# A decoder block on eight cores: the values' weights behind the root's turn, x0's turn behind head 4's, and another order of the first loads

### Which function is being tuned?

```python
# x: (4, 256, 128), ctx_512: (4, 1601, 64), all float32
x = x + attn(layernorm(x), w_qkv, w_out, head_scales)      # 8 heads of 16, causal
x = x + xattn(layernorm(x), ctx_512, ctx_512, Wq, bq, Wk, bk, Wv, bv)
x = x + ffn(layernorm(x), ...)                             # 8 experts of 512, top 2, and a shared one

def attn(x, w_qkv, w_out, head_scales):
    q, k, v = heads_of(x @ w_qkv)
    scores = q @ k.T / sqrt(16), masked causally
    geo = (q[..., :3] @ dirs)[..., :, None] * (k[..., :3] @ dirs)[..., None, :]
    attn = softmax(scores + head_scales * geo)
    return (attn @ v) @ w_out

def xattn(query, key, value, ...):
    q = query @ Wq + bq;  k = key @ Wk + bk;  v = value @ Wv + bv
    return softmax(q @ k.T) @ v
```

### Which lines change?

Three places. The values' product (`wv_bank`, which `wv2` is copied from) is put behind the root's turn, in the place of three fills, and ScalarE waits for it by a semaphore of its own. The turn of x0 that opens `x1cT_bank` is put behind the turn of head 4; its bank is now 6, and bank 4 holds the turn of head 6 and `raw`. The values' weights are loaded first on ScalarE's queue, ahead of the key pack, and SyncE's queue carries only the tokens until they and the key pack have landed.

```diff
--- before.py
+++ after.py
@@ -49,7 +49,7 @@
 MASKED = -1.0e30
 UNSCALED = 3
 
-FILL_START, FILL_LOAD, FILL_OWN, FILL_OTHER, FILL_ROW, FILL_EXP, FILL_COPY = 10, 12, 4, 3, 3, 8, 2
+FILL_START, FILL_LOAD, FILL_OWN, FILL_OTHER, FILL_EXP, FILL_COPY = 10, 12, 4, 3, 8, 2
 
 X_PACK = [("x_own", C), ("x_other", C)]
 KEY_PACK = [("wkT", C), ("dirs", C), ("hs", 1), ("seen", 1), ("head_mask", 2), ("wq", C)]
@@ -213,14 +213,14 @@
 
         heads_bank = bank(5)[:, 0:P]
 
-        turn_bank = [bank(0), bank(2), bank(3), bank(6), bank(0)]
+        turn_bank = [bank(0), bank(2), bank(3), bank(4), bank(0)]
         wout_bank, w2_bank, bq2_bank = bank(1)[:, 0:W], bank(1)[:, W:W + P + 1], bank(1)[:, 2 * W:2 * W + P + 1]
         wv_bank = bank(6)[:, T:T + W]
         rden_bank = bank(2)[:, 0:P]
-        x1cT_bank, x1_bank = bank(4)[:, 0:P], bank(7)[:, 0:W]
-
-
-        raw_bank, row_bank, bias_bank = bank(6)[:, 0:P], bank(5)[:, 0:P], bank(5)[:, P:P + 1]
+        x1cT_bank, x1_bank = bank(6)[:, 0:P], bank(7)[:, 0:W]
+
+
+        raw_bank, row_bank, bias_bank = bank(4)[:, 0:P], bank(5)[:, 0:P], bank(5)[:, P:P + 1]
         cturn_bank = [bank(0), bank(2), bank(4), bank(5)]
         TURNS = [(0, 4), (4, 8), (8, 11), (11, KT)]
         early_bank, late_bank = bank(1)[:, 0:P], bank(3)[:, 0:P]
@@ -243,7 +243,6 @@
         @block.sync
         def _(sp):
             sp.dma_start(x_in[:], x_pack).then_inc(x_loaded, 16)
-            sp.dma_start(wv_in[:], w_v).then_inc(wv_loaded, 16)
 
             sp.wait_ge(x_loaded, 16)
             sp.wait_ge(key_loaded, 16)
@@ -410,12 +409,12 @@
             mm(bq2_bank[:, 0:P], cf("wkT2"), query_bias, start=True, stop=True)
             mm(bq2_bank[:, P:P + 1], query_bias, cf("bk"), start=True, stop=True).then_inc(weights_filled, 1)
             turn_head(4)
+
+            pe.wait_ge(x0_ready, 2)
+            mm(x1cT_bank, x0[:, 1:V], ident[:], start=True, stop=False)
             turn_head(5)
-
-            pe.wait_ge(x0_ready, 2)
             mm(x1_bank, ident[:], x0[:], start=True, stop=False)
             turn_head(6)
-            mm(x1cT_bank, x0[:, 1:V], ident[:], start=True, stop=False)
 
             pe.wait_ge(probsT_ready[0], 1)
             turn_head(7)
@@ -447,13 +446,12 @@
 
             pe.wait_ge(w2_ready, 1)
             step(0, bq2, True)
-            mm(wv_bank, cf("wvT2"), centre[:], start=True, stop=True)
             pe.wait_ge(x1cT_ready, 1)
             mm(raw_bank, w2[:, 0:P], x1cT[:], start=True, stop=True).then_inc(raw_filled, 1)
             mm(bias_bank, x1cT[:], w2[:, P:P + 1], start=True, stop=True)
             pe.wait_ge(rstd_ready, 3)
             tr(row_bank, rstd[:, 2:3].to_broadcast([P, P]), ident[:]).then_inc(roots_turned, 1)
-            fill(FILL_ROW, 2, 256, start=False)
+            mm(wv_bank, cf("wvT2"), centre[:], start=True, stop=True).then_inc(weights_filled, 1)
 
             pe.wait_ge(qx_ready, 1)
             step(0, qx, False).then_inc(cscore_filled, 1)
@@ -572,6 +570,7 @@
                 a.activation(squares[:], x1_bank[:, 1:W], ACT.Square, accum_out=var_eps[:, n:n + 1]
                              ).then_inc(var_ready, 1)
 
+            act.dma_start(wv_in[:], w_v).then_inc(wv_loaded, 16)
             act.dma_start(key_in[:], key_pack).then_inc(key_loaded, 16)
             act.wait_ge(causal_ready, 1)
             copy(masks[:, 0:P], causal[:, 0:P]).then_inc(seen_ready, 1)
@@ -614,6 +613,7 @@
             sum_squares(2, x1_filled)
             act.wait_ge(raw_filled, 1)
             copy(raw[:], raw_bank).then_inc(raw_ready, 1)
+            act.wait_ge(weights_filled, 2)
             copy(wv2[:], wv_bank).then_inc(wv_ready, 1)
 
             def exp_keys(n, dst, src, group):
```

### What does the profiler show before the change?

One profiled execution on the slowest core, in us unless ns is written; L12 is line 12 of the kernel. 1 busy time (PEld: TensorE's weight loads), 2 busy tenths in 40 slices (PEclk: granted clock), 3 DMA queues, 4 the chain that ended last, 5 costly groups with the idle time before them and its releaser, 6 DMA issues.

```text
span 47.7 us, 1070 instructions; the slowest of 8 cores (47.0 to 47.7 us)
## 1 busy us (share of the span) xinstructions
PE 43.1 (90%) x388; PEld 37.1 (78%) x388; DVE 25.6 (54%) x84; ACT 26.1 (55%) x89; POOL 7.0 (15%) x25
## 2 busy tenths in 40 slices
PE   1999999999999997999999999999999999999400
PEld 1888978559966675868886789999999999999200
DVE  1006725499961123696971412892698995177430
ACT  0934255499976203029764931399999947620000
POOL 5650971000000040000000031019200000000000
PEclk9999999999999999999999999999999999999998
DMA  0380048999999899998998810000000000000001
GB/s 0 47 268 16 0 82 272 315 228 252 312 258 350 278 344 309 371 361 268 316 334 350 351 81 0 7 0 0 0 0 0 14 0 0 0 0 0 0 0 55
DMA packets 1733, 6.96 MB, mean 146 GB/s; under 512 B 320, under 2 KB 832, under 8 KB 1344
## 3 DMA queue, kind: packets, MB, share of 16 engines
q1 hardware_dynamic: 1440, 6.43, 42.7%
q10 hardware_dynamic: 288, 0.46, 3.5%
HBM read 6.83 MB, written 0.07 MB: 145 GB/s over the span
## 4 chain that ended last, share of the span: by engine, by line
PE 90%; DVE 4%; issue 1%; DVEq 0%
PE even L528 18%; PE odd L541 17%; PE odd L324 8%; PE even L434 5%; PE even L383 4%; PE even L483 4%; PE even L475 3%; PE odd L395 2%; PE odd L434 2%; PE odd L489 2%; PE even L333 2%; PE odd L475 2%; PE even L365 1%; PE odd L339 1%; PE odd L365 1%; PE odd L327 1%
## 5 line engine op out<-in xcount | busy, mean ns | idle before, releaser
L541 PE MATMUL odd<-expert_in,hid 128*128 128x128 f32 x72 | 9.0, 275 | 0.0
L541 PEld LDWEIGHTS odd<-expert_in,hid 128*128 128x128 f32 x72 | 8.5, 192 | 0.0
L656 ACT ACTIVATE hid<-even,ffn_in 128x128 f32<-128x128 f32 x24 | 6.5, 369 | 1.3 <-PE even L528 1.3
L528 PE MATMUL even<-x3T,expert_in 128*128 128x128 f32 x48 | 6.4, 277 | 0.0
L528 PEld LDWEIGHTS even<-x3T,expert_in 128*128 128x128 f32 x48 | 5.8, 192 | 0.0
L324 PE MATMUL odd<-zeros 128*128 128x128 bf16 x41 | 4.9, 279 | 1.0 <-DVE zeros L671 1.0
L279 POOL TENSOR_TENSOR rstd<-var_eps,minus_half 128x1 f32<-128x1 f32 x4 | 2.2, 549 | 21.9 <-ACT squares L572 20.3
L324 PEld LDWEIGHTS odd<-zeros 128*128 128x128 bf16 x41 | 4.1, 131 | 1.2 <-DVE zeros L671 1.0
L656 ACT ACTIVATE hid<-pre,ffn_in 128x128 f32<-128x128 f32 x12 | 3.6, 388 | 0.8 <-DVE pre L777 0.8
L813 DVE SCALAR_TENSOR_TENSOR acc<-odd,mix,acc 128x128 f32<-128x128 f32 x8 | 2.8, 351 | 2.0 <-PE odd L541 1.9
L528 PE MATMUL even<-x3cT,expert_in 128*128 128x128 f32 x24 | 3.0, 278 | 0.0
(11 more groups left out here) (194 smaller groups left out, 79.1 us busy)
## 6 DMA issues: line engine op xcount, KB each, us to landing
expert_in<-expert_w SPq DMA_DIRECT2D x3, 1536.0 KB, 15.3
down_b_in<-down_b SPq DMA_DIRECT2D x1, 576.0 KB, 20.7
crows<-ctx_rows SPq DMA_DIRECT2D x1, 416.0 KB, 7.7
cT<-ctxT SPq DMA_DIRECT2D x1, 400.5 KB, 6.1
cross_in<-cross_pack ACTq DMA_DIRECT2D x1, 257.5 KB, 6.0
key_in<-key_pack ACTq DMA_DIRECT2D x1, 194.0 KB, 3.4
x_in<-x_pack SPq DMA_DIRECT2D x1, 128.0 KB, 3.2
wv_in<-w_v SPq DMA_DIRECT2D x1, 64.0 KB, 3.2
```

Of the source, the lines that this page charges most:

```text
L528: last = mm(up_bank[e % 4][:, i * P:(i + 1) * P], up_in(e, i), x3cT[:] if e < UNSCALED else x3T[:], start=True, stop=True)
L541: last = mm(b, hid[:, e % 4, i, :], down_in(e, i), start=(i == 0), stop=(e < E and i == IT - 1))
L656: a.activation(hid[:, e % 4, i, :], pre[:, e, i, :] if e < UNSCALED else up_bank[e % 4][:, i * P:(i + 1) * P], ACT.Gelu, bias=ff("up_b")[: ...
```

### How long did it take before?

| what | value |
| --- | --- |
| time, median of 3 runs | 49.44 us (49.38, 49.44, 50.0) |
| the profiled execution | 49.48 us, span of its slowest core 47.7 us |
| TensorE, matmul | busy 43.1 us, 90% of the span |
| ScalarE, VectorE, GpSimd | busy 26.1, 25.6, 7.0 us |
| the chain that ended last | TensorE 90%, VectorE 4%, issue 1% |
| TensorE's waits longer than 0.2 us | 1.0 us for the zeros, 0.3 us for `qx` |
| key pack, 194 KB, ScalarE's queue | issued at 0.75 us, 3.4 us to landing |
| tokens, 128 KB, and values' weights, 64 KB, SyncE's queue | 3.2 us each to landing |

### What did the forecast say?

TensorE, busy 90% of the span, was taken to bound the kernel, with hand-overs between engines on its chain. 49.44 + 0.2 (start) - 0.05 (heads) - 0.25 (root) = 49.34, about 49.35 us; range 48.95 to 49.75.

### What happened to the run time?

The edit cost 1.2% of the run time.

| | before | after |
| --- | --- | --- |
| median of all runs | 49.47 us (49.38 to 50.0, 4 runs) | 50.66 us (49.72, 50.41, 50.9, 51.08) |
| ratio, after to before | 1 | 1.0117, 95% interval 1.0062 to 1.0171 |
| profiled execution, spans of the eight cores | 47.0 to 47.7 us | 46.5 to 49.1 us |

The kernel became slower, by 1.2% in the ratio and by 2.4% in the medians of all runs.

What follows compares the result with a forecast made beforehand.

Steps and rivals of the forecast that it cites:

- The start: Loads before the first products: key pack issued at 1.17 us instead of 0.75, delay put at 0.2 us, not the full 0.42.
- strongest contrary case: Key pack 0.42 us later on the slowest core, only 0.1 regained at `qx` because the root's turn sets it: 49.75 us.
- The heads: Heads' stage on TensorE: moving x0's turn only reorders an engine with hardly a gap; gain 0.05 us.
- The root's turn: Centred state to `qx`: values' product moved behind, so raw product starts at 17.18 and `qx` comes earlier; gain 0.25 us.

### Why was the prediction wrong?

The time forecast was 49.35 us, within 48.95 to 49.75; measured were 50.66 us as the median of all runs, against 49.47 for the kernel before, and a ratio of 1.0117 (1.0062 to 1.0171).

**The cause.** The key pack is issued at 1.18 us instead of 0.75, behind the values' weights. On most cores that does no harm, but on a few some of its packets (4 of its 144 on the slowest core) move about a microsecond after the rest, and the pack lands near 4.8 us instead of 3.8. Where TensorE is then still at its slower rate, the core ends late by more than that (49.1 us against 47.3 for a punctual one), and the slowest of eight cores sets the time. With the new load order alone the kernel took 51.25 us against 49.42; with the moved products and the old loads 49.23; with all of the change but the two loads of ScalarE's queue exchanged, key pack first, 49.23.

**The start (the step that failed).** The prediction put the key pack's delay at 0.2 us, on the ground that the three loads end together shortly after 4 us in either order, and its strongest contrary case had 0.42 us. As a mean of the cores this was even too dear: the first use of the pack moved from 3.93 to 4.05 us, and six cores of eight used it by 3.9 us, 0.3 us before the slowest core of the kernel before. What it left out is the spread. It read one core and one execution, and none of its cases had a core on which the pack takes longer from issue to landing than in that reading (3.4 us before, 3.6 on the two late cores and 2.5 to 2.7 on the others now); the time of this load, issued late, has a tail. How late the issue is matters, counted over one profiled execution of each kernel:

| the key pack is issued | cores that use it after 4.6 us |
| --- | --- |
| at 0.75 us (kernel before, products alone, key pack first) | 0 of 24 |
| at 0.97 us, the values' weights at 1.17 on SyncE's queue | 0 of 8 |
| at 1.18 us, behind the values' weights (the change, its loads alone, the change with more fills) | 7 of 24 |
| at 1.17 us on SyncE's queue, the other load at 0.75 | 0 of 8 |
| at 1.17 us on SyncE's queue, the other load at 1.23 | 3 of 8 |
| at 1.22 us, alone on ScalarE's queue, the values' weights at 1.17 on SyncE's | 7 of 8 |
| at 1.39 us, behind the values' weights at 0.97 | 7 of 8 |

Why the packets stray is not settled. Shown is that neither a load ahead on the same queue (alone on its queue at 1.22 us it was late on 7 of 8 cores), nor ScalarE's queue (it strays on SyncE's as well), nor ScalarE's table load behind the issue (put first, it did not help: 51.26 us) is needed for it. The issue time by itself does not order the rows: between 1.17 and 1.22 us they hold 0 of 8, 7 of 24, 3 of 8 and 7 of 8, and the last two are those in which the other load is issued near 1.2 us too. Nor does every load issued late stray: the values' weights, issued at 1.17 to 1.18 us with the key pack at 0.97 or before, landed within 3.2 us of their issue on all 32 cores. What part the size of the load has, and what part the load beside it, was not separated.

**What a late core pays.** The prediction counted a delay one for one. On the slowest core the copy that needs the pack started 1.05 us after that of a punctual core, but the core ended 1.8 us after it (49.1 against 47.3 us). The rest is TensorE's rate: it kept its slower rate, with a pair of products in 0.64 us and not 0.39, until about 9.8 us, where the punctual core left it at 6.4. That the idle stretch of 0.55 us held the slower rate is not shown, and the runs speak against it as the only reason. With the products moved, the loads on their old queues and the key pack's issue held back to 1.22 us, two cores first used the pack at 5.54 and 5.55 us, after idle stretches of 1.28 and 1.29 us: the one went on at the slower rate and ended at 50.4 us, the other at the faster and ended at 48.0. Over all profiled executions 24 cores used the pack after 4.6 us; the 11 whose first pair of products behind the wait ran at the faster rate (0.46 to 0.57 us, against 0.76 or 0.77) ended at 47.1 to 48.0 us, the other 13 at 47.8 to 50.4, and every core of 48.9 us or more is among these. In these executions a loss of this size took both, the late landing and a TensorE still at its slower rate. What decides when the rate rises stays open; in the changed kernel punctual cores too leave the slower rate anywhere between 3.9 and 6.4 us. With six more fills ahead of the wait, which left no gap to speak of, the one late core ended at 47.8 us and no core of four runs above 48.2.

**The heads.** Forecast was a gain of 0.05 us from moving x0's turn. Measured: none; from the first exponential to the division by the denominators it is 5.87 us in both kernels. The part up to the reciprocal of the denominators is 0.14 us longer, because head 5's turn now stands behind x0's and one of the copies of turned probabilities waits for it (0.22 us), and the part behind it is shorter by as much.

**The root's turn.** Forecast were 0.25 us less from `x1cT` to `qx`, with the values' product in the time of the dropped fills and the gain kept to the end. This step held: the stretch went from 1.62 to 1.40 us, 0.22 less, and from `qx` to the last result all cores of both kernels take 27.1 us. The moved products alone, with the old loads, gave 49.23 us against 49.42, a ratio of 0.9947 (0.9915 to 0.9978).

So the parts that were reckoned from waits were off by 0.05 us or less, and the sum failed on the term of the load, whose size was taken from one punctual core where the metric takes the latest of eight. The contrary case adds up to 49.76 us, not 49.75, and failed on the same term: the changed kernel's median lies 0.9 us above it.

### What carries over to other kernels?

Where the slowest of several cores is the metric, a load that gates the first products is judged by its latest landing over all cores and several executions, not by one trace: issue it first, since 0.4 us of delay in the issue made a microsecond on some cores. What the landing then costs depends on the rate that TensorE has by then: read the length of the first products behind the wait, and not the idle stretch alone. A change that makes most cores quicker and the median worse has this shape, and the list of cores shows it before anything else.

### What did the runs show of the hardware that was not expected?

- The 194 KB pack, issued 0.4 to 0.6 us later, had a tail. On the two late cores of the changed kernel 3 of its 128 rows moved 0.9 us after the others, with no traffic in between, and 15 of 16 signals of the landing were in by 3.74 us, the last at 4.79 and 4.75. With the new load order alone it was 3 and 6 rows on two late cores and 39 and 37 on the other two. With both queues issuing near 1.2 us two loads on different queues landed late together.
- Tokens alone on SyncE's queue were used from 3.01 to 3.29 us on all eight cores, where it was 3.20 to 3.96 with the values' weights right behind them and the key pack issued at once. The exchanged order of ScalarE's two loads brought them back to 3.54 to 3.96, so it was the key pack's early issue that made them slow, not the values' weights on their queue.
- ScalarE issues a load while its table load runs: the table load started at 0.74 us and lasts 1.28 us, the issue came at 0.97.
- Two cores of one execution stood still for 1.28 and 1.29 us up to the same moment; the first pair of products behind it took 0.76 us on the one and 0.46 on the other.
- The granted clock read 1.00 in stretches in which pairs of like products started 0.43 us apart and in such with 0.23.
